# Causal masks of two consecutive exp tiles written together on TensorE

### Which function is being tuned?

```python
# layer 1, attention: x [32, 512, 256] after layer norm, 16 heads of 16
q, k, v = split(x @ w_in.T)
scores = einsum('bhqd,bhkd->bhqk', q, k) / sqrt(16)
dgrid = pos[None, :] - pos[:, None]
scores += where(dgrid > 0, -inf, slopes[h] * dgrid)
attn = softmax(scores)
ctx = einsum('bhqk,bhkd->bhqd', attn, v)
x = x + ctx @ w_out.T
```

### Which lines change?

`joint_order` also makes the set `together`: the pairs of exp tiles (c, p) and (c, p + 1), p even, where the step that used the second tile's bank last stands ahead of exp tile p in the list. For these pairs TensorE waits for both banks at tile p, writes all four mask matmuls, and then the exp matmul of p; tile p + 1 then has its exp matmul alone. Other pairs stay as they were. The two tiles of a pair always lie in the same group of four heads, so they share the mask operand and its rows. Nothing else is touched: same list, same banks, same matmuls.

```diff
--- before.py
+++ after.py
@@ -233,6 +233,12 @@
             slots[ring] += 1
             banks[L, kind, c, k] = n, last.get((ring, n))
             last[ring, n] = L, kind, c, k
+    banks["together"] = set()
+    place = {step: n for n, step in enumerate(order)}
+    for c, p in product(range(NB), range(0, PAIRS, 2)):
+        layer, kind, batch, k = banks[1, "exp", c, p + 1][1]
+        if place[layer, batch, kind, k] < place[1, c, "exp", p]:
+            banks["together"].add((c, p))
     return order, banks
 
 
@@ -1240,13 +1246,22 @@
                 pe.wait_ge(m_loaded, 16 * M_ROWS * (b * NQUAD + quad + 1))
             at = HALF_ROWS * (s // HALF)
             q0, nq = span(T)
-            wait_bank(pe, "exp", b, p)
-
             group = slice(at, at + HALF_ROWS)
-            for half in range(2):
-                queries = slice(half * HALF_ROWS, (half + 1) * HALF_ROWS)
-                pe.matmul(ps_rest[:, bank("exp", b, p), queries], maskb[group, half, :],
-                          identb[group, at:at + HALF_ROWS], start=(half == 0), stop=False, skip_group_check=True)
+            both = banks["together"]
+            if (b, p - 1) in both:
+                masks = ()
+            elif (b, p) in both:
+                masks = (p, p + 1)
+            else:
+                masks = (p,)
+            for tile in masks:
+                wait_bank(pe, "exp", b, tile)
+            for tile in masks:
+                for half in range(2):
+                    queries = slice(half * HALF_ROWS, (half + 1) * HALF_ROWS)
+                    pe.matmul(ps_rest[:, bank("exp", b, tile), queries], maskb[group, half, :],
+                              identb[group, at:at + HALF_ROWS], start=(half == 0), stop=False,
+                              skip_group_check=True)
             pe.matmul(ps_rest[:, bank("exp", b, p), 0:nq],
                       k_op[at:at + KB, par, s % HALF, T * P:(T + 1) * P],
                       q_op[at:at + KB, par, s % HALF, q0:q0 + nq],
```

### What did one profiled run look like?

One profiled execution on the slowest core, in us unless ns is written; L12 is line 12 of the kernel. 1 busy time (PEld: TensorE's weight loads), 2 busy tenths in 40 slices (PEclk: granted clock), 3 DMA queues, 4 the chain that ended last, 5 costly groups with the idle time before them and its releaser, 6 DMA issues.

```text
span 634.5 us, 10696 instructions; the slowest of 8 cores (610.6 to 634.5 us)
## 1 busy us (share of the span) xinstructions
PE 552.7 (87%) x3616; PEld 304.6 (48%) x3616; DVE 414.2 (65%) x1130; ACT 321.7 (51%) x672; POOL 220.2 (35%) x269
## 2 busy tenths in 40 slices
PE   1688999797999898999599888899999989999984
PEld 1334333352344433455246554556656546566564
DVE  5497788576788778585266877465764466485233
ACT  1102878464578457666363455446554444456510
POOL 2661221224623137133752761025442403103204
PEclk9855999798599979699697979579969885599876
DMA  6735223213051313429812539239402950001020
GB/s 156 138 166 84 39 28 45 41 48 52 2 85 42 51 41 53 132 67 107 112 34 71 80 39 163 82 45 120 67 10 64 138 69 3 3 19 52 3 67 33
DMA packets 29186, 41.98 MB, mean 66 GB/s; under 512 B 3562, under 2 KB 18192, under 8 KB 28864
## 3 DMA queue, kind: packets, MB, share of 16 engines
q1 hardware_dynamic: 28876, 41.04, 36.4%
q10 hardware_dynamic: 256, 0.26, 0.2%
HBM read 14.29 MB, written 6.92 MB: 33 GB/s over the span
## 4 chain that ended last, share of the span: by engine, by line
PE 61%; DMA 17%; DVE 10%; SPq 4%; issue 3%; POOL 3%; ACT 2%; ACTq 0%; DVEq 0%; POOLq 0%
PE ps_rest L1250 9%; PE ps_pv L499 8%; PE ps_max L466 7%; DMA q_op<-qparts 7%; PE ps_pv L1270 7%; PE ps_rest L1280 5%; DMA k_heads<-qparts 4%; PE ps_max L1230 4%; DVE maxima L810 4%; DMA q_op<-mrows 3%; PE ps_rest L1311 3%; PE ps_rest L479 3%; PE ps_rest L1248 2%; PE ps_rest L555 2%; PE ps_rest L1296 1%
## 5 line engine op out<-in xcount | busy, mean ns | idle before, releaser
L810 DVE TENSOR_REDUCE maxima<-ps_max 128x1 f32<-128x512 f32 x256 | 163.0, 682 | 51.0 <-PE ps_max L466 50.5
L600 ACT ACTIVATE probs<-ps_rest 128x512 f32<-128x512 f32 x256 | 138.4, 599 | 77.1 <-PE ps_rest L479 76.2
L1567 DVE CUSTOM_DVE_ANT_0 ps_max<-ps_max,mask 128x512 f32<-128x512 f32 (+3 forms) x256 | 122.1, 510 | 80.2 <-PE ps_max L1230 78.5
L1364 ACT ACTIVATE probs<-ps_rest 128x512 f32<-128x512 f32 (+3 forms) x256 | 102.3, 441 | 92.7 <-PE ps_rest L1250 86.5
L466 PE MATMUL ps_max<-k_op,q_op 48*128 48x512 f32 x256 | 118.5, 543 | 28.8 <-DMA q_op<-qparts 13.6
L479 PE MATMUL ps_rest<-q_op,k_op 50*128 50x512 f32 x256 | 110.3, 508 | 7.3 <-DVE o_rows L866 7.1
L1250 PE MATMUL ps_rest<-q_op,k_heads 53*128 53x512 f32 (+3 forms) x256 | 105.9, 452 | 0.0
L466 PEld LDWEIGHTS ps_max<-k_op,q_op 48*128 48x128 f32 x256 | 51.3, 220 | 104.6 <-DVE maxima L810 68.2
L1230 PE MATMUL ps_max<-k_heads,q_op 51*128 51x512 f32 (+3 forms) x256 | 89.3, 425 | 4.0 <-DVE maxima L1567 3.4
L499 PE MATMUL ps_pv<-probs,v_op 128*32 128x512 f32 x512 | 76.9, 677 | 0.0
L1230 PEld LDWEIGHTS ps_max<-k_heads,q_op 51*128 51x128 f32 x256 | 47.9, 214 | 54.2 <-DVE maxima L1567 31.2
(11 more groups left out here) (166 smaller groups left out, 770.3 us busy)
## 6 DMA issues: line engine op xcount, KB each, us to landing
q_op<-qparts SPq DMA_DIRECT2D x48, 256.0 KB, 6.7
k_heads<-qparts SPq DMA_DIRECT2D x24, 256.0 KB, 8.0
w_parts<-k_heads SPq DMA_DIRECT2D x1, 2560.0 KB, 7.5
xin<-in_x SPq DMA_DIRECT2D x4, 512.0 KB, 6.4
xres<-in_x SPq DMA_DIRECT2D x4, 512.0 KB, 4.3
x_mid<-xo SPq DMA_DIRECT2D x4, 512.0 KB, 3.8
xin<-x_mid SPq DMA_DIRECT2D x4, 512.0 KB, 8.9
xres<-x_mid SPq DMA_DIRECT2D x4, 512.0 KB, 5.2
```

The lines of the kernel that those rows point to most:

```text
L600: act.activation(probs[:, n % RING, j, :], ps_rest[:, bank("exp", b, p), :], ACT.Exp).then_inc(ps_out["exp"], 1)
L810: dve.tensor_reduce(at, ps_max[:, bank("max", c, k), :], AX.X, ALU.max).then_inc(ps_out["max"], 1)
L1364: act.activation(probs[:, n % RING, j, 0:nq], ps_rest[:, bank("exp", b, p), 0:nq], ACT.Exp).then_inc(ps_out["exp"], 1)
L1567: dve.tensor_tensor_reduce(row, row, mask[:, S - keys:S], 1.0, LOWEST, ALU.add, ALU.max, at).then_inc(ps_out["max"], 1)
```

### How fast was the old version?

| | us |
|---|---|
| median of 3 runs | 634.46 |
| lowest, highest | 629.46, 644.4 |
| the profiled execution, its own time | 636.25 |
| its span, slowest core (core 3) | 634.5 |
| spans of the eight cores | 610.6 to 634.5 |
| TensorE matmuls busy | 552.7 (87%) |
| VectorE busy | 414.2 (65%) |
| ScalarE busy | 321.7 (51%) |
| GpSimd busy | 220.2 (35%) |
| mask matmuls, line 1248, busy (512 in the page's span) | 63.6 |
| exp matmuls, line 1250, busy (256) | 105.9 |
| causal max matmuls, line 1230, busy (256) | 89.3 |
| TensorE idle ahead of the masks | 10.1 |

### What was expected?

The prediction put TensorE at 61% of the chain of waits; 128 pairs saving about 0.08 us each gave about 10 us of TensorE time, half of it taken: 634.5 - 5 = 629.5 us, range 621 to 637.

### Faster or slower?

The kernel now needs 4.4% more time.

| | before | changed |
|---|---|---|
| time, median (us) | 638.6 (6 runs) | 655.7 (6 runs) |
| lowest, highest | 629.5, 644.4 | 653.6, 665.1 |
| ratio, 95% interval | | 1.0436 (1.0366 to 1.0507) |
| spans of the eight cores, profiled execution | 610.6 to 634.5 | 625.5 to 651.7 |
| exp, mask and max matmuls | 256, 512, 256 | 256, 512, 256 |

The change made the kernel 4.4% slower.

What follows compares the result with a forecast made beforehand.

Steps and rivals of the forecast that it cites:

- Which matmuls there are, and that only their order changes: In the causal layer on TensorE: no matmul added or removed, 512 mask matmuls stay; passages from score matmuls to masks change.
- three tiles of lead instead of four: Ahead of a pair's masks: second bank asked for one tile earlier; ScalarE takes 0.6 us a tile, TensorE steps every 0.38.
- The 1.8 us of bank waits on core 3: In the causal layer before the change: the mask group waited on ScalarE for its bank only 1.8 us in 8 places.
- This way to a slower end: At 128 pairs in bursts: a stall of 0.12 us each, not made up, gives 650 us; slower by over 2%: 0.05.
- passing from a score matmul to masks costs 0.10 us: On TensorE: an exp matmul of 512 columns streams for 0.213 us, the next masks begin 0.31 us after it.
- to another score matmul 0.02 us: Between a pair's exp matmuls: passage as cheap as in runs of like matmuls, saving about 0.08 us a pair, 10 us total.
- half of the gain: At the kernel's end: 5 us of about 10 us saved, as TensorE is some 61% of the chain and other work intervenes.

Runs made afterwards that it cites:

- 111: The changed kernel, grouping only the pairs whose second bank was last used ahead of the exp tile before the pair: 1.0205 of the kernel before, 646.8 us.
- the other 17 pairs: The changed kernel, grouping only pairs whose second bank was last used between the exp tile before the pair and the pair: 1.0105, 640.8 us.

### Why was the prediction wrong?

Forecast were 629.5 us (621 to 637) and, with a chance of 0.82, a change within 2%; measured were 655.7 us and 4.4% slower.

The main cause: in the changed kernel TensorE waits for the second bank of a pair before it starts the first tile, and that bank is often not yet read out. TensorE then idled ahead of the masks for a bank 6.9 us a core (before: under 0.1 us), and as it works its queue in order, everything behind the wait stood too. With these early waits alone, and the masks written as before, the mean span of the cores was 642.7 us, against 622.2 of the kernel before and 640.0 of the full change: the waits account for the whole loss. With only those 43 of the 128 pairs grouped that have at least three steps of TensorE's list between the last use of the second bank and the pair, no such wait was seen, and the kernel was 0.6% faster than before.

Point by point:

- **Which matmuls there are, and that only their order changes.** Right: 512 mask and 256 exp matmuls before and after.
- **That the second bank is asked for with three tiles of lead instead of four, at no cost.** This is the step that failed: the sum of the forecast had no term for these waits, and the runs showed 6.9 us of idle time a core and the whole loss in it. It failed in two ways. First, it took the ring of four banks as if only exp tiles went through it. Transposes, projections and output tiles take banks of it as well. The change grouped all 128 pairs, and only 36 of them have a second bank last used by the exp tile three ahead of the pair's first; for 43 it is the tile two ahead, for 15 the one just ahead, for 34 some other task. Second, three tiles of lead didn't suffice either where the exp tiles came in a burst: with the early waits alone, 18 such pairs gave 5.3 of the some 13 us by which the first tiles' masks came later at the full clock. The 1.8 us of bank waits on core 3 (weight loads counted with the matmuls) was read as a sign of room, but it told of the old place of the wait: there the tasks between the two exp tiles, such as 3.06 us of projections, had given ScalarE its time. This way to a slower end was named in the prediction, as a ScalarE that falls behind in a burst, with 0.12 us for each pair and 650 us in all, and given 5%. Its total came near; the real stalls were fewer and longer, 18 visible ones on one core, up to 0.83 us.
- **That a bank wait costs what it idles.** Not said, but assumed. The profile shows as idle only what is left when the modelled end of the last matmul is past. In one stall the time from exp matmul to exp matmul grew by 1.10 us (0.33 to 1.43), with 0.72 us shown as idle. With the early waits alone, the first tiles' masks came some 13 us later in all at the full clock, where 6.1 us a core were shown as idle.
- **That passing from a score matmul to masks costs 0.10 us, and to another score matmul 0.02 us.** The first held, the second failed. The 0.02 us was read from another kind of matmul (128 rows, projections; their median is 0.120 us from start to start). From one exp matmul of a pair to the other it is 0.259 us, where 384 columns stream in 0.160 (384 / 2.4 GHz): the passage costs the same 0.10 us. So a pair saves 0.013 us at the full clock, not 0.08, and 128 pairs 1.7 us, not 10.
- **That half of the gain would reach the end.** By these times 1.7 us were there to pass on. With the 43 pairs grouped that have three steps between, the kernel took 0.9942 of its time (0.9900 to 0.9984), and its mean span was 3.6 us shorter. That is more than these times explain, and where the rest comes from is open.
- **The clock.** It was left out of the sum. The mean granted clock fell from 0.852 to 0.842 with the change and to 0.839 with the waits alone, and stood at 0.848 and 0.852 with 111 and with the other 17 pairs grouped, where fewer stalls were left. In the kernel before, a line fitted through the spans and clocks of its cores falls by 5.4 us of span for 0.01 more of clock. So 0.01 is about 5 us: an estimate, which with the 11.4 us that the pairs took longer at the full clock comes near the 17.7 us by which the mean span grew. A lower clock went with more stalls in these kernels; that the stalls lower it wasn't tested apart from them.

The Trainium skill, "Perfetto Trace Analysis", section "Matmul Optimizations", advises to use all eight PSUM banks for parallelism. This kernel uses all eight, and its trace shows what counts beside their number. In the changed kernel TensorE once stood idle for 0.72 us, up to 487.04 us, until an exp tile's second bank was read out; the two projections next in its list take banks that had been read out by 485.96 us.

### What carries over to other kernels?

A bank of a ring is not free because its last user stands ahead in the list; it is free when the engine that reads it is done, and that engine has its own queue. Before a wait is moved up, look for each place at who used the buffer last and how much work of the waiting engine lies between: here two steps of its list or fewer were often too few, and with three or more no stall was seen. And a count of waits in the old profile says nothing of a wait's new place. Take the price of a passage between two instructions from the very pair of shapes that will stand next to each other.

### What did the runs show of the hardware?

- After a score matmul the next matmul that used the same 64 rows of the array began 0.10 us after its columns had streamed, whether it was a bf16 mask or another score matmul: at the full clock 0.262 us to the first mask (0.330 - 0.068) and 0.259 us to the next score matmul, for 384 columns that take 0.160 us. The max matmuls, on the other 64 rows, started meanwhile (in one pair of the changed kernel at 482.89 us, between its exp matmuls at 482.68 and 482.94). For plain back-to-back matmuls the Trainium skill, "TensorE: Matmul & The Clock Gate", section "Wait — 56ns, not 53.3ns?", states a start-to-start time of the columns at 2.4 GHz and about 2.5 ns. The score matmuls of this trace don't keep to that; each brings its own weights (53 rows of 128 four-byte values).
- Idle time in the profile understates a stall of TensorE: 6.1 us a core shown with the early waits alone, where the matmuls behind these waits came some 13 us later at the full clock.
